# Shared products with the values for pairs of heads, plain fp32 scores for heads 4 to 7, and scalings moved to ScalarE in a transformer layer

## The diff under test

Five things are changed; the lists of calls of all engines are reordered with them.

- Scores of heads 4 to 7: keys and queries are stored once, in fp32, and multiplied by one plain product per key tile instead of three narrow ones. Their three low parts on VectorE are gone.
- Values: the probabilities of two heads are stored interleaved, 64 query columns of one beside 64 of the other. A product with the values takes 128 such columns, so a pair takes 1+2+3+4 = 10 products instead of 2 x (2+4) = 12. y is transposed in the same layout, and the gate product reads one head's columns out of it.
- Units 7 to 13 are scaled by ScalarE instead of GpSimd (8 to 12) and VectorE (7, 13).
- The bias rows of output projection and feed-forward stay one fp32 row instead of a high and a low one in a zeroed 128-row tile. The norm rows' sign is set by VectorE, so one product spreads them instead of five.
- The residual of the second half is added by VectorE instead of two products with the identity. The order of the loads at the start is changed.

```diff
-SPLIT_UNIT = UNITS.index(("K", 1))
+PLAIN_UNIT = UNITS.index(("K", 1))
+SPLIT_UNIT = UNITS.index(("K", 2))
...
+        kTp = sb("kT_plain", [P, T])
+        qTp = sb("qT_plain", [P, GROUP // 2, 2 * TQ])
...
-        pr = sb("probs", [P, 2, CW])
+        pr = sb("probs", [P, 2, 2 * DW])
...
-        yn = sb("y_T", [P, 2, TQ])
+        yn = sb("y_T", [P, 2, 2 * TQ])
...
-        brow = sb("layer_bias_rows", [P, 2 * DIM], F32R)
+        brow = sb("layer_bias_rows", [1, 2 * DIM])
...
+        def prob_tile(pair, kt, i):
+            at = 2 * (DCOL[kt] + STEP * (i - kt))
+            return pr[:, pair % 2, at:at + 2 * STEP]
...
             def pair_scores(s):
...
                 for kt in range(NT):
                     o = pair_ps[min(kt, 1)][:, PAIR_COL[kt]:PAIR_COL[kt] + 2 * PIECE[kt]]
+                    if g == 0:
+                        m = mm(o, kTp[:, P * kt:P * (kt + 1)], qTp[:, n, 2 * STEP * kt:2 * TQ], True, True)
+                        continue
                     passes = ((0, 0), (0, 1), (1, 0))
...
-            def values(s):
-
-                g = s // GROUP
-                pe.wait_ge(probs_done, s + 1)
+            def values(n):
+
+                p, g = n // 2, 2 * (n // 2) // GROUP
+                pe.wait_ge(probs_done, 2 * p + 2)
...
-                for j in range(NQT):
-                    o = ps[:, Y_BANKS[s % 2], (HD + 1) * j:(HD + 1) * (j + 1)]
-                    last = STRIDE * (j + 1) - 1
-                    for kt in range(last + 1):
-                        q = query_col(kt, P * j)
-                        m = mm(o, pr[:, s % 2, q:q + P], V[:, kt, g, :], kt == 0, kt == last)
+                for j in range(2):
+                    i = 2 * (n % 2) + j
+                    o = ps[:, Y_BANKS[n % 2], (HD + 1) * j:(HD + 1) * (j + 1)]
+                    for kt in range(i + 1):
+                        m = mm(o, prob_tile(p, kt, i), V[:, kt, g, :], kt == 0, kt == i)
...
-                mm(z_psum(s), gw[:, s, :], yn[:, s % 2, :], True, True).then_inc(gate_mm, 1)
+                mm(steps(z_psum(s)), gw[:, s, :], y_of_head(s), True, True).then_inc(gate_mm, 1)
...
-                    mm(o_ps.rearrange("p (j d) -> p j d", j=NQT), onesr[:],
-                       brow[:, 0:DIM].unsqueeze(1).broadcast_to([P, NQT, DIM]), False, False)
+                    mm(o_ps.rearrange("p (j d) -> p j d", j=NQT), ones[0:1, :],
+                       brow[:, 0:DIM].unsqueeze(1).broadcast_to([1, NQT, DIM]), False, False)
...
-                mm(f_ps[j], onesr[:], brow[:, DIM:2 * DIM], True, False)
-
-            def second_residual(j):
-                mm(f_ps[j], ident, x1[:, j, :], False, False)
+                pe.wait_ge((yq_done, yn_done)[j], HEADS)
+                mm(f_ps[j], ones[0:1, :], brow[:, DIM:2 * DIM], True, False).then_inc(bias_spread, 1)
...
+            def second_residual(j):
+
+                dve.wait_ge(x1_done[j], 1)
+                dve.wait_ge(bias_spread, j + 1)
+                nc.vector.tensor_tensor(f_ps[j], f_ps[j], x1[:, j, :], ALU.add).then_inc(res_added, 1)
```

The order of the loads, of ScalarE's calls with the seven scalings, and of GpSimd's without them:

```diff
+            row_trig()
+            queries()
+            x_half(0)
+            first_up_weights()
             x_half(1)
-            row_trig()
-            x_half(0)
-            queries()
             key_trig()
-            layer_rows()
-            first_up_weights()
             wq_rest(1)
...
+            scale_unit(7)
...
+            scale_unit(8)
...
+            scale_unit(9)
...
+            scale_unit(10)
...
+            scale_unit(11)
...
+            scale_unit(12)
...
+            scale_unit(13)
...
-            unit_scaled(pool, nc.gpsimd, 8)
...
-            unit_scaled(dve, nc.vector, 7)
```

More of the change, by code:

```diff
@@ L334, in layer_program @@
         out_mm = sem("out_mm")
+        bias_spread = sem("bias_spread")
+        res_added = sem("res_added")
         fabs_done = sem("fabs_done")
@@ L530, in layer_rows @@
             def layer_rows():
-                sp.dma_start(brow_in[:, NQ:NB], small[:, NSMALL + NQ // P:NSMALL + BC]).then_inc(layer_bias_in, 16)
+                sp.dma_start(brow[:], small[:, NSMALL + NQ // P:NSMALL + BC]).then_inc(layer_bias_in, 16)
             def residual_rows():
@@ L581, in norm_rows @@
             def norm_rows():
[L583 to L593, removed]
+                pe.wait_ge(norm_signed, 1)
+                mm(norm_ps, ones[0:1, :], nrow[:], True, True).then_inc(norm_spread, 1)
             def latent(k):
@@ L671, in turn @@
                 pe.wait_ge(kq_ready, turn_before(i))
-                if i == SPLIT_UNIT + 1:
+                if i == PLAIN_UNIT + 1:
                     pe.wait_ge(D_done, NQT)
-                if i > SPLIT_UNIT + 1:
+                if i > SPLIT_UNIT:
                     pe.wait_ge(kq_lo, turn_before(i) - SPLIT_UNIT)
                 for n in range(unit_width(i)):
-                    if UNITS[i][0] == "Q" and i > SPLIT_UNIT:
+                    if UNITS[i][0] == "Q" and i > PLAIN_UNIT:
                         pair = ps[:, turn_bank(i), 2 * HD * (n // 2):2 * HD * (n // 2 + 1)]
@@ L755, in values @@
                 for i in range(2):
-                    if s == MEAN_AT[i]:
+                    if n == MEAN_AT[i]:
                         pe.wait_ge(fabs_done, 2 * i + 2)
-                        for n in range(2):
-                            m = mm(ps[:, Y_BANKS[s % 2], MEAN_COL:MEAN_COL + 1], ones, wsum[:, 2 * i + n:2 * i + n + 1], n == 0, n == 1)
+                        for k in range(2):
+                            m = mm(ps[:, Y_BANKS[n % 2], MEAN_COL:MEAN_COL + 1], ones, wsum[:, 2 * i + k:2 * i + k + 1], k == 0, k == 1)
@@ L761, in values, with turn_y @@
                 m.then_inc(pv_done, 1)
[L763 to L772, removed]
+            def turn_y(n):
+                pe.wait_ge(yq_done, n + 1)
+                if n == 0:
+                    pe.wait_ge(kq_ready, PLAIN_UNIT + 1)
+                pe.wait_ge(gt_done, min(2 * (n // 2), Z_ALONE))
+                pe.wait_ge(yn_done, n)
+                for j in range(2):
+                    m = pe.transpose(yT_ps[:, P * j:P * (j + 1)], yq[:, n % 2, j, :], ident)
@@ L839, in second_layer @@
                 pe.wait_ge(hlo_done, g + 1)
+                if g == 0:
+                    pe.wait_ge(res_added, j + 1)
                 for part in range(2):
@@ L851, in _ @@
             project(3)
+            project(4)
             turn(0)
-            project(4)
+            project_keys(5)
             turn(1)
-            project_keys(5)
+            values_of(0)
             turn(2)
-            values_of(0)
             selection_scores(0)
@@ L862, in _ @@
             scores(0)
-            values_of(1)
+            project_keys(8)
             turn(3)
             turn(4)
-            project_keys(8)
             project(9)
+            values_of(1)
             project(10)
-            scores(1)
+            turn(5)
             values_of(2)
             project_keys(11)
+            scores(1)
+            values_of(3)
             project(12, 0)
-            turn(5)
-            values_of(3)
+            project(12, 1)
             scores(2)
-            project(12, 1)
             turn_mask(0)
@@ L880, in _ @@
             turn(6)
+            scores(3)
+            turn(7)
             values(0)
-            scores(3)
+            values(1)
             turn_y(0)
[L884 to L887, removed]
+            pair_scores(4)
             turn_y(1)
             turn(8)
-            pair_scores(4)
+            values(2)
+            gate(0)
+            values(3)
             gate(1)
-            turn(9)
-            values(3)
             pair_scores(6)
             turn_y(2)
+            turn(9)
             output(0)
+            turn_y(3)
             output(1)
@@ L900, in _ @@
             values(4)
-            pair_scores(8)
-            turn_y(3)
             values(5)
             gate(3)
+            pair_scores(8)
+            turn_y(4)
             turn(11)
+            output(2)
+            turn_y(5)
             pair_scores(10)
-            turn_y(4)
-            output(2)
             gate(4)
+            turn(12)
             values(6)
-            turn(12)
-            turn_y(5)
+            gate(5)
             values(7)
-            gate(5)
+            output(3)
+            turn(13)
+            turn_y(6)
+            output(4)
             values(8)
[L916 to L919, removed]
+            turn_y(7)
+            pair_scores(12)
             gate(6)
-            pair_scores(12)
-            turn_y(7)
             values(9)
             gate(7)
-            values(10)
+            pair_scores(14)
             turn_y(8)
             output(5)
+            turn_y(9)
             output(6)
+            values(10)
             gate(8)
-            pair_scores(14)
-            turn_y(9)
             values(11)
@@ L935, in _ @@
             output(7)
+            turn_y(11)
             values(12)
+            values(13)
+            turn_y(12)
```

(213 more changed lines are left out.)

190 lines of the change are left out of this document (81 added, 109 removed).

## The program it belongs to

```python
x = L0_attn_x
x = _layernorm(x + attention(x))
x = _layernorm(x + feed_forward(x))

# attention
q = (x @ w_q + b_q).reshape(b, t, HEADS, HEAD_DIM)
kv = (x @ w_down + b_down) @ w_up + b_up           # k and v, 4 heads each
q = _apply_rotary(_rmsnorm(q, qn_w), emb)
k = _apply_rotary(_rmsnorm(k, kn_w), emb)
# sel: the 64 best keys of head 0's first 64 dimensions, the own position, causal
scores = jnp.einsum('bhqd,bhkd->bhqk', q, k) / math.sqrt(HEAD_DIM)
scores = jnp.tanh(scores / SOFTCAP) * SOFTCAP
scores = scores + _alibi_bias(HEADS, t)[None] + amask
attn = jax.nn.softmax(scores, axis=-1)
y = jnp.einsum('bhqk,bhkd->bhqd', attn, v)
gate = jax.nn.sigmoid(jnp.einsum('bhtd,hde->bhte', y, gate_w) + gate_b[None, :, None, :])
y = (y * gate).transpose(0, 2, 1, 3).reshape(b, t, HEADS * HEAD_DIM)
return y @ w_o + b_o

# feed-forward, _bit_quant rounds the weights to -1, 0, 1
h = jnp.einsum('bsd,fd->bsf', x, _bit_quant(w1)) + b1
h = jax.nn.gelu(h, approximate=False)
return jnp.einsum('bsf,df->bsd', h, _bit_quant(w2)) + b2
```

## Where the time went without the edit

| | |
|---|---|
| time, median of 3 (range) | 125.59 us (125.54 to 125.61) |
| the profiled execution's own time | 125.9 us |
| its span on the profiled core | 123.8 us |
| TensorE busy | 116.9 us, 94% of the span, 723 instructions |
| VectorE busy | 93.5 us, 76% |
| ScalarE busy | 76.8 us, 62% |
| GpSimd busy | 64.1 us, 52% |
| chain that ended last | TensorE 76%, DMA 7%, VectorE 7%, ScalarE 2% |
| first query projection starts, by the chain | 13.90 us, behind its transfer |
| low part on VectorE, 128x512 of queries | 6, 0.685 us each |
| unit scaled on VectorE | 2, 0.766 us each |
| granted TensorE clock | 0.992 to 0.999 on the eight cores |

### Profiler output for the unedited kernel

How to read it: one execution, slowest core, us unless ns; L and a number is a source line. 1 busy time by engine, 2 the same in 40 slices (tenths; PEclk the granted TensorE clock), 3 DMA queues, 4 the chain that set the end, 5 groups by cost and what they waited for, 6 DMA issues and landing times.

```text
span 123.8 us, 2311 instructions; the slowest of 8 cores (122.2 to 123.8 us)
## 1 busy us (share of the span) xinstructions
PE 116.9 (94%) x723; PEld 98.0 (79%) x723; DVE 93.5 (76%) x237; ACT 76.8 (62%) x230; POOL 64.1 (52%) x67
## 2 busy tenths in 40 slices
PE   6999899999999997999999999999999999999960
PEld 6994664476665596999999999998999988799950
DVE  2006697999999999889799988688758535486972
ACT  0912896499989687984787865596456332626500
POOL 8784578999958993899748044260313100030021
PEclk9999999999999999999999999999999999999999
DMA  3889998980000059800000000000000000000002
GB/s 101 180 205 249 366 367 279 310 318 40 0 0 3 0 177 283 301 9 0 0 5 0 0 3 0 5 0 0 0 0 0 5 0 0 0 0 5 3 0 85
DMA packets 3630, 10.21 MB, mean 82 GB/s; under 512 B 929, under 2 KB 1761, under 8 KB 3106
## 3 DMA queue, kind: packets, MB, share of 16 engines
q1 hardware_dynamic: 3184, 10.03, 26.4%
q10 hardware_dynamic: 434, 0.03, 0.2%
HBM read 9.79 MB, written 0.26 MB: 81 GB/s over the span
## 4 chain that ended last, share of the span: by engine, by line
PE 76%; DMA 7%; DVE 7%; SPq 3%; issue 2%; ACT 2%; POOLq 0%; POOL 0%; DVEq 0%
PE psum L573 68%; DMA x_queries_T_and_w_q<-in_x_wq 7%; PE psum L685 4%; PE psum L772 3%; DVE softcapped L1388 2%; SPq L498 1%; DVE distance L1379 1%; SPq L488 1%; DVE rotated L475 1%; ACT squares L1007 1%; DVE rotation_terms L442 1%; DVE rotation_terms L456 1%; DVE qT_hi_lo L1393 0%; DVE kT_hi_lo L1393 0%; POOLq L141 0%
## 5 line engine op out<-in xcount | busy, mean ns | idle before, releaser
L573 PE MATMUL psum<-V_and_twos,probs 128*128 128x129 f32 x192 | 24.1, 276 | 0.3 <-ACT probs L1077 0.3
L573 PEld LDWEIGHTS psum<-V_and_twos,probs 128*128 128x128 f32 x192 | 23.2, 192 | 0.9 <-ACT probs L1077 0.5
L467 POOL TENSOR_TENSOR rotated<-rotation_terms 128x512 f32<-128x512 f32 (+1 forms) x11 | 14.5, 1317 | 11.4 <-PE psum L685 5.7
L1388 DVE SCALAR_TENSOR_TENSOR softcapped<-distance,softcapped 128x640 f32<-128x640 f32 x16 | 16.3, 1036 | 0.1
L573 PE MATMUL psum<-x_queries_T_and_w_q 128*128 128x512 f32 (+2 forms) x40 | 15.8, 518 | 0.3 <-DMA x_queries_T_and_w_q<-in_x_wq 0.3
L573 PE MATMUL psum<-w_o,y_gated 128*128 128x256 f32 x64 | 15.7, 381 | 0.1
L1700 POOL TENSOR_SCALAR rope_tables<-x_queries_T_and_w_q,w_half_scale 128x512 f32<-128x512 f32 x4 | 7.3, 1824 | 15.8 <-DVE ternary_weights L1417 7.0
L1007 ACT ACTIVATE squares<-psum 128x128 bf16<-128x128 f32 x48 | 13.1, 325 | 3.0 <-PE psum L573 2.8
L1077 ACT ACTIVATE probs<-softcapped 128x640 f32<-128x640 f32 x16 | 11.8, 739 | 4.3 <-DVE softcapped L1388 4.0
L1704 POOL TENSOR_TENSOR ln_rstd<-ln_var,minus_half 128x1 f32<-128x1 f32 x4 | 2.2, 559 | 22.5 <-DVE ln_var L1459 22.5
L573 PEld LDWEIGHTS psum<-w_o,y_gated 128*128 128x128 f32 x64 | 11.6, 190 | 1.8 <-DVE y_gated L1439 0.5
(11 more groups left out here) (113 smaller groups left out, 252.5 us busy)
## 6 DMA issues: line engine op xcount, KB each, us to landing
w_o<-in_w_o SPq DMA_DIRECT2D x1, 2048.0 KB, 14.1
x_queries_T_and_w_q<-in_w SPq DMA_DIRECT2D x2, 1024.0 KB, 8.2
x_queries_T_and_w_q<-in_x_wq SPq DMA_DIRECT2D x3, 512.0 KB, 15.0
gate_w<-in_gate_w SPq DMA_DIRECT2D x1, 1024.0 KB, 17.8
x_queries_T_and_w_q<-in_x_wq SPq DMA_DIRECT2D x2, 384.0 KB, 8.2
x_keys_T_and_w_down<-in_x_down SPq DMA_DIRECT2D x2, 288.0 KB, 5.0
distance<-in_dist SPq DMA_DIRECT2D x1, 320.0 KB, 15.1
gate_w<-in_trig SPq DMA_DIRECT2D x1, 256.0 KB, 8.1
```

Of the source, the lines that this page charges most:

```text
L467: ops.tensor_tensor(s, rot[:, i % 2, 0, 0:HD * n], rot[:, i % 2, 1, 0:HD * n], ALU.add).then_inc(added[i], 1)
L573: return pe.matmul(o, lhsT, rhs, start=start, stop=stop, skip_group_check=True)
L1388: nc.vector.scalar_tensor_tensor(v, D[:].rearrange("p (k c) -> p k c", c=STEP), -slope(s) / SOFTCAP, v, ALU.mult, ALU.add).then_inc(biased ...
```

## Timing with the edit

Run time went up by 2.7%.

The changed kernel takes 129.05 us (median of 4, 128.48 to 129.3) against 125.6 us of the kernel before: a ratio of 1.0266, 95% interval 1.0228 to 1.0305. It is slower by 3.4 us, where 3.5 us less were forecast.

A forecast was written before the change was run, and what follows sets the result against it. TensorE was taken to bound the kernel; the terms -4.0 + 0.5 - 0.5 + 0.8 - 1.0 - 0.5 + 1.2 sum to -3.5 us, so 125.6 us becomes 122.1 us, range 119.4 to 124.6 us.

The forecast's parts named there:

- TensorE bounds the kernel: From 50 to 80 us TensorE never idles, so what leaves it should leave the time, if the other engines keep up.
- ScalarE will be almost full and its work late, +1.2 us: 40 to 80 us: seven units' scalings add 9.3 us to ScalarE, so tanh, exponentials and y copies come late, +1.2 us.
- The prediction's own way to a slower kernel: 40 to 80 us: ScalarE bounds, values products wait for two exponentials, TensorE idles 5 us or more; end near 127 us.
- Ten instead of twelve products with the values for a pair of heads: Values products: 160 of 192 instructions stay, at 0.125 us each, -4.0 us.
- Plain fp32 scores of heads 4 to 7: Scores: 24 narrow passes leave (4.3 us), 16 fp32 instructions come (4.9 us), about +0.5 us.
- Bias rows that stay one fp32 row: Unsplit bias rows: two fp32 instructions where one stood, +0.8 us in all, partly ahead of work that waits anyway.
- Queries sent second instead of fourth: At the start: the first projection runs while the keys still travel, -1.0 us.
- Less work for VectorE around the stall at 40 us: Around 40 us: VectorE loses three low parts, two scalings and two small copies, -0.5 us.
- The second residual added by VectorE: In the tail: four residual instructions leave (-1.0 us), half of which filled a wait for ScalarE's copy of x1, -0.5 us.

## Looking back

### Why the prediction was wrong

**The main cause.** The prediction said: TensorE bounds the kernel, so work taken from it leaves the time, and against this stand only 1.2 us for a full ScalarE. It priced instructions and put the new order of ScalarE's calls at nothing; it never asked what each call of the new list waits for. That is the step that failed. The change puts ScalarE's copy of x's rows into PSUM (`place_residual`) ahead of the gate tanh of head 1 instead of behind it. ScalarE now comes to it at about 52 us, while the rows are the second to last load and landed at 51.8 us on one core and at 54.5 us on the slowest. On five of eight cores ScalarE stood there 2.1 to 2.6 us, the tanh behind it came late, and TensorE, whose next transposition needs that tanh, idled 1.6 to 2.2 us. On the slowest core TensorE's clock then stood at half for about 6.8 us, which cost another 3.4 us, and at least one core in every execution shows such a lowered mean clock: the slowest ended at 126.7 us, the ones that did not wait at 121.1 us. The time is that of the slowest core, so gap and clock ate the 2 us that the other work had gained, and 3.4 us more. With these rows and the small bias rows loaded ahead of the feed-forward weights, and nothing else altered, the changed kernel took 124.11 us against 125.94 us of before, a ratio of 0.984 instead of 1.027. With the late loads kept and only the copy moved behind that tanh, it took 124.16 us, a ratio of 0.988. With the copy in its place and nine useless products on TensorE in the gap, the clock held and the ratio was 1.001. With the copy moved early in the old kernel alone, that took 129.78 us against 125.64 us, a ratio of 1.032.

The Trainium skill, page "TensorE: Matmul & The Clock Gate", says in "Architectural detail: the array is 16× 32×32, not 1× 128×128" that ScalarE's queue is strictly first in, first out. The trace agrees: on the slowest core the tanh's input was complete at 52.65 us, and the tanh began at 56.21 us, behind a copy that waited for its rows until 54.51 us and the scalings between. The same page of the Trainium skill says in "HAM oscillation — how this bites in real kernels" that waits for data make the chip gate TensorE's clock again, so that the matmuls after them start slow. By that, a gap costs more than its length, and the trace of the slowest core agrees: 1.96 us idle, then 3.4 us of lost clock. The waits that the Trainium skill describes in that section are longer, about 3 to 5 us; here 1.96 us was enough on one core, and gaps of 1.6 to 2.2 us cost no clock on four others of the same execution.

**The step "ScalarE will be almost full and its work late, +1.2 us".** The price of a scaling was right (0.33 us, 11.2 us for 34), and so was the filling: on a core that did not wait ScalarE was busy 18.6 + 17.2 = 35.8 us from 40 to 80 us. But it cost nothing that shows. On that core TensorE was idle 0.09 us from 40 to 60 us and not at all from 60 to 80 us. ScalarE was harmful through one wait in its order, not through its load. The prediction's own way to a slower kernel was this load, and products with the values that wait for the exponentials of two heads, with an end near 127 us. It had the side right for a wrong reason: TensorE's wait for an exponential, 0.3 us before, is gone from the waits of all eight cores.

**The terms of the sum.** Without the fault the change gained 1.8 us, about half of the 3.5 us.
- Ten instead of twelve products with the values for a pair of heads, forecast -4.0 us: -4.2 us of busy time. Right.
- Plain fp32 scores of heads 4 to 7, forecast +0.5 us (its own figures, 4.9 - 4.3, give 0.6): the four shapes of the plain products are busy 2.0 + 1.6 + 1.2 + 0.8 = 5.6 us, in place of 4.2 us of narrow passes, so +1.4 us. That is 0.35 us an instruction; the 0.31 us scaled from the output products' price was too cheap.
- Bias rows that stay one fp32 row, forecast +0.8 us: on a core with its full clock the 512-column one takes 1.12 us instead of 0.5 us, the two of the second half 1.4 us instead of 0.7 us, so +1.3 us.
- Queries sent second instead of fourth, forecast -1.0 us: TensorE's transposition of the mask begins at 39.2 to 40.2 us on the eight cores (mean 39.5 us), and at 38.5 to 40.2 us (mean 39.4 us) before; where only the copy was moved, with the same start, the mean is 39.8 us. So the first 40 us gained nothing on the mean; the core that was slowest before gained 1.0 us, another lost 0.7 us. TensorE has new waits there, 0.7 us for ScalarE's copy of the latent and 0.5 us for that of the keys, which points to the keys as what sets the pace.
- Less work for VectorE around the stall at 40 us, forecast -0.5 us: on core 0 TensorE's idle time from 40 to 60 us fell from 0.94 us to 0.09 us, -0.85 us.
- The second residual added by VectorE, forecast -0.5 us: from the last gated row to TensorE's last product the chain took 12.60 us on core 0 of before and 12.42 us after, so -0.2 us.

Two things were in no term. The output and gate products took more busy time on every core, 16.5 against 15.7 us and 10.1 against 9.6 us where the clock held, at the same number of instructions; the mean length of one output product hardly changed (383 against 381 ns), that of a gate product did (398 against 383 ns). Why is open: no run isolated it. And the norm rows, spread by one product instead of five, fell from 2.2 to 1.1 us in the first 14 us. Busy times of pipelined matmuls overlap, so these terms are not to be added up to the tenth.

### What to carry to other kernels

When a list of an in-order engine is reordered, ask of every call in it that depends on a transfer when that transfer lands on the slowest core, and compare it with when the engine now comes to the call; a wait there holds everything behind it, however little it has to do with the transfer. A load that one small, early call needs does not belong behind megabytes that are needed much later. On several cores read the spans and clocks of all of them first: here the span went down by about 2 us on the undisturbed cores (121.1 us against a mean of 123.0 us), while the slowest of eight decided, and a fault that strikes about one core in four strikes nearly every execution. Where a gap in front of TensorE can't be removed, filling it with useless products can be cheaper than the clock it would lose; here it brought 3.3 us.

### What the runs showed of the hardware that was not expected

- A gap of 1.96 us was enough to put TensorE at 1.2 GHz for about 6.8 us on core 5, while core 1 of the same execution idled 2.2 us at the same place and kept its clock at 1.00 in every window from 50 to 68 us. In the old kernel with the early copy, gaps of 1.0 to 1.9 us cost no clock, and gaps of 2.9 to 3.3 us put it at half for about 3.4 us each. So the length of a gap alone does not decide. The Trainium skill, "TensorE: Matmul & The Clock Gate", section "What's actually happening", says that the gate's windows run free of the kernel; by that, the same gap can strike one core and miss another, which fits these two cores, though no run here tests it.
- The same 256 KB load, issued at about the same time (42.7 to 43.1 us), took 9.1 us to land on core 0 and 11.4 us on core 5. No run shows why. A list that just fits on one core misses by over 2 us on another.
